# Attention and feed-forward layer on eight cores: the second softmax bound is formed at other places of the attention loop

## Chip, cores and metric

One Trainium2 chip, all eight cores, one launch. Every core runs the same program on its own share of the rows and no core talks to another. The metric is the time of the slowest core in microseconds. On each core five engines run their own instruction queues and meet at semaphores: TensorE (PE; its weight loads are PEld), VectorE (DVE), ScalarE (ACT), GpSimd (POOL) and SyncE (SP), which issues most DMA transfers.

## What is computed

One layer on x of shape (2, 4096, 2048):

```python
cq = norm(x @ w_dq); q = cq @ w_uq                      # 16 heads, 96 + 32 (rope)
ckv = norm((x @ w_dkv)[..., :128]); kr = rope(rest)      # 4 key groups, 64 + 64
scores = q @ k.T / sqrt(128)                             # causal
out = softmax(scores) @ v                                # v has 256 columns per group
x = layernorm(x + out @ w_o)
h = bitlinear(x, w_up)                                   # 8-bit rows, ternary weights
x = layernorm(x + bitlinear(relu(h) ** 2, w_down))
```

## The kernel before

A core owns 1024 rows of queries, in eight tiles of 128 (`OWN`), and keeps all keys of its sequence. The program is written in stages: projections of keys and queries, the attention loop, the output product and first layer norm, then the two feed-forward products. Only the loop matters here.

**The loop.** Query tile i and key group g make an index n = 4i + g, from 0 to 31. For each n the keys are taken in up to a few *groups* of at most 1536 columns of scores: `PAIRS` lists these 197 groups in the order in which they run. Within an n the first group is the diagonal one (four key tiles, 1280 columns), then come whole ones of 1024 or 1536 columns. Group 20 is the last of n = 7, groups 21 to 24 are n = 8, 25 to 28 are n = 9, 29 to 32 are n = 10. `LAST_OF[n]` is the last group of n.

At step k of the loop TensorE waits for the exponential of group k, issues `scores(k + 2)` (L749, with the mask's small matmuls on L752), then one small piece of work in PSUM bank 7, then `values(k)` (L773), which adds up the weighted values of n. ScalarE runs `exps(k)` (L1620) for one group after the other: exponential of the score bank, with a bias per row from the tile `negB`. It needs scores(k), and the values of group k - 3 to be done since it writes the same buffer. VectorE copies the sums of a finished n out of PSUM (`unnormed`, L1239, tile obe) and empties bank 7.

**Bank 7.** Each step has at most one such piece, by the plan `BANK7`, which `bank7_turns` draws up: `sums` (L801; VectorE then takes reciprocals in `weigh`, L1247), `spread` (L812; VectorE then scales the result in `normed`, L1252), `unit` (a piece of the product of the value and output weights, L787; VectorE's copy is L1257), and once each `qnorm` (L671) and `bound` (L684). Each piece waits until VectorE has read the bank after the one before. The planner also says at which steps VectorE sums a piece of the feed-forward weights (`SUM_AT`, L1262). From the places of units and sums follows the order of the transfers (`STREAM`) that fill the ring of buffers. GpSimd casts the output weights from this ring (L549).

**The second bound.** `negB` holds, for each row, minus a bound on its scores: largest key norm times query norm, under a root. It is formed in two parts: the first for query tiles 0 to 4 ahead of the loop, the second for tiles 5 to 7, needed from group 85 on, within it. The second goes like this:
- the norms of query tile 7 on TensorE (`norms(8)`, step 18) and their maximum on VectorE (`nred`, L1159);
- `bound_of(1)` on VectorE: maximum over key norms (L1168), a copy (L1169) and the product (L1171, tile rt);
- `root(1)` on ScalarE: Ln and Exp of half of it, each on 4 x 3 numbers (L1575, L1577). It waits for the product;
- `bound_rows(1)` on VectorE (L1176, tile ex), one instruction;
- `bound(1)` on TensorE (two small f32 matmuls, the turn of bank 7 at step `BOUND_AT`) and its copy to negB on VectorE (`bound_spread`, L1183).

Of the kernel before, what the change touches and what calls it, by code (L numbers as in the profile page):

```python
# [68 lines left out]
def attention_pairs():  # L69
    pairs = []  # L70
    for i in range(OWN):
        for g in range(NKV):
            n = i * 4 + g
            if n < SPLIT:
                runs = [([(4 * i, 0, 0, 512), (4 * i + 1, 1, 512, 384)], True),
                        ([(4 * i + 2, 2, 0, 256), (4 * i + 3, 3, 256, 128)], True)]
            else:
                runs = [([(4 * i, 0, 0, 512), (4 * i + 1, 1, 512, 384),
                          (4 * i + 3, 3, 896, 128), (4 * i + 2, 2, 1024, 256)], True)]
            kt, left = 0, -(-4 * i // 3)  # L80
            while kt < 4 * i:
                w = -(-(4 * i - kt) // left)
                runs.append(([(kt + a, 0, 512 * a, 512) for a in range(w)], False))
                kt, left = kt + w, left - 1
            for r, (tiles, diag) in enumerate(runs):
                pairs.append(Pair(n, tiles, diag, r == 0, r == len(runs) - 1))
    return pairs
# [3 lines left out]
PAIRS = attention_pairs()  # L91
# [4 lines left out]

EARLY = 2 * SPLIT
LOOP_AT = 8
QNORM_AT, BOUND_AT = 18, 23


def bank7_turns():
    turns, sum_at = {QNORM_AT: ("qnorm", 7), BOUND_AT: ("bound", 1)}, {}
    ends = {k: n for n, k in LAST_OF.items()}
    first, last = BOUND_AT + 5, len(PAIRS) - 3
    units, sums = 0, 0
    due = {k + 2: n for n, k in LAST_OF.items() if 4 <= n < 31}
    norms = [(what, n) for n in range(4) for what in ("sums", "spread")]
    for k in range(EARLY, len(PAIRS) + 4):
        if k in due:  # L110
            norms += [("sums", due[k]), ("spread", due[k])]
        goal = 64 * (k - first) / (last - first)
        seam = k - 1 in ends
        want = units < 64 and k >= first and units < goal + 2
        if k in turns:
            pass
        elif seam and want:
            turns[k] = ("unit", units)
        elif norms:
            turns[k] = norms.pop(0)  # L120
        elif want and (k - 1 not in turns or units < goal):
            turns[k] = ("unit", units)
        if turns.get(k, ("",))[0] == "unit":
            units += 1
        if k not in turns and k >= BOUND_AT - 4 and not seam and k not in ends and sums < 32 and 2 * sums < units + 6:
            sum_at[k] = sums
            sums += 1
    assert units == 64 and not norms, (units, norms)
    return turns, sum_at


BANK7, SUM_AT = bank7_turns()


# [39 lines left out]
def _write(c):  # L174
# [27 lines left out]
    with top:  # L202
# [211 lines left out]
        with nc.Block() as blk:  # L414
# [641 lines left out]
            def _(v):  # L1056
# [100 lines left out]
                def nred(r):  # L1157
                    v.wait_ge(pe1, c("pe1", "norms", r))
                    done1(v.tensor_reduce(km[0:36, r:r + 1], bank(7)[0:36, :], axis=AX.X, op=ALU.max), "nred", r)  # L1159
# [5 lines left out]
                def bound_of(b):  # L1165
                    lo, hi = BOUNDS[b]
                    own1()
                    done1(v.tensor_reduce(kmx[0:4, :], km[0:4, 0:hi], axis=AX.X, op=ALU.max))  # L1168
                    done1(v.tensor_copy(qm[0:4, lo:hi], km[32:36, lo + 1:hi + 1]))  # L1169
                    own1()  # L1170
                    done1(v.tensor_scalar(rt[0:4, lo:hi], qm[0:4, lo:hi], kmx[0:4, 0:1], None, op0=ALU.mult), "kq2", b)  # L1171

                def bound_rows(b):
                    lo, hi = BOUNDS[b]
                    v.wait_ge(act1, c("act1", "root", b))
                    done1(v.tensor_tensor(ap3(ex, 4 * lo, [[32, 4], [4, hi - lo], [1, 4]]),  # L1176
                                          ap3(rt, lo, [[8, 4], [1, hi - lo], [0, 4]]),
                                          ap3(constb, 0, [[NCB, 4], [0, hi - lo], [1, 4]]), op=ALU.mult), "bound", b)

                def bound_spread(b):  # L1180
                    lo, hi = BOUNDS[b]
                    v.wait_ge(pe1, c("pe1", "bound", b))
                    done1(v.tensor_scalar(negB[:, 4 * lo:4 * hi], bank(BOUND_BANK[b])[:, 4 * lo:4 * hi], -CSC, None,  # L1183
                                          op0=ALU.mult), "negB", b)
# [48 lines left out]
                def unnormed(n):  # L1233
                    v.wait_ge(pe2, c("pe2", "pv", LAST_OF[n]))
                    last = n - 4 if n < 28 else n - 1
                    if last >= 0:
                        v.wait_ge(pe2, c("pe2", "l", last))
                        v.wait_ge(dve2, c("dve2", "ot", last))
                    done2(v.tensor_copy(ob_of(n)[:], bank(slot_bank(n))), "o", n)  # L1239

                def weigh(n):
                    v.wait_ge(pe2, c("pe2", "l", n))
                    if n >= 2:
                        v.wait_ge(pe2, c("pe2", "bc", n - 2))
                    r0 = n % 2 * 4
                    with nc.allow_low_precision(reason="a weight of a bf16 product, rounded once"):
                        done2(v.reciprocal(rec[:, r0:r0 + 4], bank(7)[:, 0:4]), "rec", n)  # L1247

                def normed(n):
                    v.wait_ge(pe2, c("pe2", "bc", n))  # L1250
                    v.wait_ge(dve2, c("dve2", "o", n))
                    done2(v.tensor_tensor(Q4[n // 4][:, n % 4 * 512:(n % 4 + 1) * 512], ob_of(n)[:], bank(7),  # L1252
                                          op=ALU.mult), "ot", n)

                def wunit(u):
                    v.wait_ge(pe2, c("pe2", "wunit", u))
                    done2(v.tensor_copy(Wp[u // 4][:, u % 4 * 512:(u % 4 + 1) * 512], bank(7)), "wp", u)  # L1257

                def wsums(k):
                    item = ("ws", k)  # L1260
                    landed(v, item)
                    done2(v.tensor_reduce(wsum[:, k:k + 1], ring[SLOT[item]][:], axis=AX.X, op=ALU.add,  # L1262
                                          apply_absolute_value=True), "ws", k)
# [7 lines left out]
                unnormed(3)  # L1271
                o_at = {LAST_OF[n] + 1: n for n in range(4, 32)}
                for k in range(LOOP_AT, len(PAIRS) + 1):
                    if k == QNORM_AT + 2:
                        bound_of(1)
                    elif k == QNORM_AT + 4:
                        bound_rows(1)
                    if k in o_at:
                        unnormed(o_at[k])
                    what, n = BANK7.get(k, ("", 0))  # L1280
                    if what == "unit":
                        wunit(n)
                    elif what == "sums":
                        weigh(n)
                    elif what == "spread":
                        normed(n)
                    elif what == "qnorm":
                        nred(8)
                    elif what == "bound":
                        bound_spread(n)  # L1290
                    if k in SUM_AT:
                        wsums(SUM_AT[k])
# [221 lines left out]
            def _(a):  # L1514
# [97 lines left out]
                def exps(k):  # L1612
                    p_ = PAIRS[k]
                    if p_.first and p_.n in (0, 4 * FEW):
                        a.wait_ge(dve1, c("dve1", "negB", 1 if p_.n else 0))
                    a.wait_ge(pe2, c("pe2", "s", k))
                    if k >= 3:
                        a.wait_ge(pe2, c("pe2", "pv", k - 3))
                    at0 = score_col(k)
                    a.activation(E[k % 3][:, 0:p_.width], ps[:, at0:at0 + p_.width], AF.Exp, scale=CSC,  # L1620
                                 bias=negB[:, p_.n:p_.n + 1]).then_inc(act2, 1)
                    c.up("act2", "exp", k)
# [13 lines left out]
                qcopy(7)  # L1636
                for k in range(9, len(PAIRS)):
                    exps(k)
                    if k == QNORM_AT + 2:
                        root(1)  # L1640


# [185 lines left out]
```

## Time and profile before

| | |
|---|---|
| median of 3 runs | 1016.1 us (1015.78 to 1016.44) |
| the profiled execution | 1016.32 us |
| its span, slowest core (core 0) | 1014.6 us |
| spans of all cores | 1009.2 to 1014.6 us |
| TensorE busy | 943.1 us, 93% of the span |
| VectorE, ScalarE, GpSimd busy | 603.8, 495.4, 282.0 us |
| the attention loop | about 130 to 439 us |

A time in a row is microseconds from the first instruction of that core. "Idle before" in a timeline is the time for which the engine had nothing to run ahead of the row, and the arrow names what ended it. The granted clock (PEclk) is the share of TensorE's 2.4 GHz that it was given: 1.00 is 2.4 GHz, 0.50 is 1.2 GHz, and a value between them is a mean over a window that had both.

### The profile page before, as it was taken

To read this page: it belongs to the slowest core of one execution; us is meant where nothing else is said; L and a number is where in the kernel's file an instruction comes from. 1 tells how busy PE (TensorE), PEld (TensorE's weight loads), DVE (VectorE), ACT (ScalarE), POOL (GpSimd) and SP (SyncE) were. 2 spreads that over 40 slices of the span, in tenths; PEclk is the share of its full clock that TensorE was granted. 3 is DMA by queue.
4 is the path that set the end of the run, shared out by engine and by line. 5 is a ranking of instruction groups with operands and counts; after the bars stand their busy time and mean duration, and the time that the engine had idled before them with its cause. 6 is when DMAs were issued, how large, how long until landed. Compare 5 with 4: busy or idle time off the path is not lost.

```text
span 1014.6 us, 16430 instructions; the slowest of 8 cores (1009.2 to 1014.6 us)
## 1 busy us (share of the span) xinstructions
PE 943.1 (93%) x5296; PEld 475.7 (47%) x5376; DVE 603.8 (60%) x820; ACT 495.4 (49%) x561; POOL 282.0 (28%) x169
## 2 busy tenths in 40 slices
PE   1688888999999999999999999999999999999996
PEld 1566744444444444444444444444444444444444
DVE  4255654466766655238888855555568997633444
ACT  0277876899899999944351233334313650000001
POOL 3777553112212212000010222222233124322200
PEclk9899999999999999999999999999999999999998
DMA  9999925179999985558887558877738744644044
GB/s 285 340 339 329 339 96 166 34 217 308 324 296 336 335 266 180 155 177 279 277 275 278 188 186 290 273 263 264 261 142 256 241 166 128 204 166 167 1 167 166
DMA packets 32480, 232.36 MB, mean 229 GB/s; under 512 B 3600, under 2 KB 3728, under 8 KB 4496
## 3 DMA queue, kind: packets, MB, share of 16 engines
q1 hardware_dynamic: 30672, 220.82, 65.4%
q10 hardware_dynamic: 1584, 9.44, 2.6%
q0 software_dynamic: 144, 1.05, 0.3%
q8 instruction: 48, 0.79, 0.3%
q14 instruction: 32, 0.26, 0.1%
HBM read 218.71 MB, written 12.58 MB: 228 GB/s over the span
## 4 chain that ended last, share of the span: by engine, by line
PE 77%; DMA 8%; ACT 4%; DVE 4%; issue 4%; POOL 1%; SPq 0%; DVEq 0%; ACTq 0%; POOLq 0%
PE ps L925 19%; PE ps L1012 16%; PE ps L773 10%; PE ps L749 10%; PE ps L871 6%; PE ps L982 5%; DMA ring<-w_pc 5%; DMA ring<-x_pc 3%; PE ps L787 3%; PE ps L595 2%; ACT e L1620 2%; ACT kf L1553 1%; PE ps L671 1%; PE ps L1031 1%; PE ps L812 1%
## 5 line engine op out<-in xcount | busy, mean ns | idle before, releaser
L1620 ACT ACTIVATE e<-ps,negB 128x1536 bf16<-128x1536 f32 (+3 forms) x197 | 268.9, 1403 | 27.2 <-PE ps L752 13.8
L560 POOL TENSOR_SCALAR wq<-ring 128x2048 bf16<-128x2048 int32 x64 | 126.1, 1981 | 412.3 <-DVE ring L1318 201.9
L925 PE MATMUL ps<-xqA,wq 128*128 128x512 bf16 x1024 | 222.0, 379 | 1.1 <-ACT xqA L1654 1.1
L1012 PE MATMUL ps<-wq,hT 128*128 128x512 bf16 x721 | 158.2, 379 | 0.8
L925 PEld LDWEIGHTS ps<-xqA,wq 128*128 128x128 bf16 x1024 | 100.1, 98 | 121.2 <-issue 1.5
L749 PE MATMUL ps<-q,kf 128*128 128x512 bf16 (+3 forms) x568 | 150.0, 362 | 5.5 <-ACT e L1620 3.9
L773 PE MATMUL ps<-e,zt 128*128 128x512 bf16 (+3 forms) x554 | 142.8, 363 | 7.1 <-DVE obe L1239 2.1
L1012 PEld LDWEIGHTS ps<-wq,hT 128*128 128x128 bf16 x736 | 72.0, 98 | 86.8
L549 POOL CAST wob<-ring 128x2048 bf16<-128x2048 f32 x32 | 59.7, 1893 | 188.9 <-PE ps L787 183.7
L871 PE MATMUL ps<-wp,q 128*128 128x512 bf16 x500 | 111.2, 379 | 0.6
L1685 ACT ACTIVATE rl<-ps 128x512 f32<-128x512 f32 x64 | 38.2, 597 | 149.0 <-PE ps L925 132.9
L1386 DVE TENSOR_TENSOR hmx<-ps,hmx 128x512 f32<-128x512 f32 x62 | 42.8, 691 | 83.5 <-ACT rl L1685 83.4
L595 PE MATMUL ps<-wdkvb,xT 128*128 128x192 bf16 x512 | 57.4, 254 | 31.4 <-DVE wukb L1083 20.1
L749 PEld LDWEIGHTS ps<-q,kf 128*128 128x128 bf16 x576 | 55.2, 98 | 66.7 <-issue 20.6
L1728 ACT ACTIVATE mv<-mv,eps 128x1 f32<-128x1 f32 x8 | 2.4, 295 | 169.2 <-DVE mv L1503 169.2
L773 PEld LDWEIGHTS ps<-e,zt 128*128 128x128 bf16 x576 | 50.1, 98 | 59.1 <-issue 17.1
L871 PEld LDWEIGHTS ps<-wp,q 128*128 128x128 bf16 x512 | 49.7, 98 | 58.1
L498 POOL CAST xT<-ring 128x2048 bf16<-128x2048 f32 x32 | 63.4, 1981 | 40.0 <-DMA ring<-x_pc 38.1
L1262 DVE TENSOR_REDUCE wsum<-ring 128x1 f32<-128x2048 f32 x32 | 72.9, 2278 | 0.5 <-DMA ring<-w_pc 0.5
L1257 DVE CAST wp<-ps 128x512 bf16<-128x512 f32 x64 | 44.2, 691 | 37.7 <-PE ps L787 35.8
L1318 DVE TENSOR_SCALAR ring<-ring,rsdnv 128x2048 int32<-128x2048 f32 x32 | 52.1, 1637 | 16.1 <-DMA ring<-w_pc 16.1
L595 PEld LDWEIGHTS ps<-wdkvb,xT 128*128 128x128 bf16 x512 | 41.9, 101 | 37.4 <-issue 34.9
(173 smaller groups left out, 1016.5 us busy)
## 6 DMA issues: line engine op xcount, KB each, us to landing
ring<-w_pc SPq DMA_DIRECT2D x128, 1024.0 KB, 8.5
ring<-x_pc SPq DMA_DIRECT2D x32, 1024.0 KB, 13.8
ring<-wo_pc SPq DMA_DIRECT2D x32, 1024.0 KB, 9.4
out_own<-y SPq DMA_DIRECT2D x7, 1024.0 KB, 3.9
y<-x_own SPq DMA_DIRECT2D x5, 1024.0 KB, 11.0
y<-x_dram ACTq DMA_DIRECT2D x4, 1024.0 KB, 9.9
x_dram<-yt ACTq DMA_DIRECT2D x3, 1024.0 KB, 12.0
yt<-x_own SPq DMA_DIRECT2D x2, 1024.0 KB, 24.0
```

Source lines behind the costliest of these rows:

```text
L498: p.tensor_copy(xT[n % 6][:], ring[SLOT[("x", n)]][:]).then_inc(pool1, 1)
L549: p.tensor_copy(wob[n % 4][:], ring[SLOT[("wo", n)]][:]).then_inc(pool2, 1)
L560: p.tensor_scalar(wq[n % 8][:], ringi[SLOT[("wf", n)]][:], 1.0, -1.0, op0=ALU.min, op1=ALU.max).then_inc(pool4_, 1)
L595: i = e.matmul(ps[:, o_:o_ + 192], xT[n % 6][:, q_ * 512 + j * P:q_ * 512 + (j + 1) * P], wdkvb[:, dc * 192:(dc + 1) * 192], start=dc == 0 ...
L749: i = e.matmul(ps[:, at0 + o_:at0 + o_ + w], Kf[:, ko:ko + P], rhs, start=True, stop=not p_.diag)
L773: i = e.matmul(dst, zt[:, kt * P:(kt + 1) * P], E[k % 3][:, o_:o_ + w], start=p_.first and a == 0, stop=p_.last and a == len(p_.tiles) - 1)
L871: i = e.matmul(bank(k), Q4[t][:, h * P:(h + 1) * P], Wp[h][:, k * 512:(k + 1) * 512], start=h == 0, stop=h == H - 1)
L925: i = e.matmul(bank(bnk), wq[n % 8][:, k % 4 * 512 + b * P:k % 4 * 512 + (b + 1) * P], ap3(xqA, half * 4 * D + k * P, [[OWN * D, P], [D, 4 ...
L1012: i = e.matmul(bank(DOWN_BANK[oc][q]), hT[:, kb * 1024 + q * P:kb * 1024 + (q + 1) * P], wq[n % 8][:, k % 4 * 512:(k % 4 + 1) * 512], star ...
L1262: done2(v.tensor_reduce(wsum[:, k:k + 1], ring[SLOT[item]][:], axis=AX.X, op=ALU.add, apply_absolute_value=True), "ws", k)
L1318: done(v.tensor_scalar(ringi[s_][:], ring[s_][:], (rsupv if n < 32 else rsdnv)[:], None, op0=ALU.mult), "wint", n)
L1620: a.activation(E[k % 3][:, 0:p_.width], ps[:, at0:at0 + p_.width], AF.Exp, scale=CSC, bias=negB[:, p_.n:p_.n + 1]).then_inc(act2, 1)
```

## The change

The second bound's three later pieces move to later steps. The product on VectorE goes from step 20 to step 23, the root on ScalarE from behind group 20 to behind group 27, the rows on VectorE from step 22 to step 30, and the spread on TensorE (with its copy on VectorE) from step 23 to step 32. The query norms stay at step 18. A new constant `UNITS_AT = 28` keeps the start of the units at 28 and that of the weight sums at 19.

```diff
-QNORM_AT, BOUND_AT = 18, 23
+QNORM_AT, ROOT_AT, BOUND_AT = 18, 27, 32
+UNITS_AT = 28
...
-    first, last = BOUND_AT + 5, len(PAIRS) - 3
+    first, last = UNITS_AT, len(PAIRS) - 3
...
-        if k not in turns and k >= BOUND_AT - 4 and not seam and k not in ends and sums < 32 and 2 * sums < units + 6:
+        if k not in turns and k >= UNITS_AT - 9 and not seam and k not in ends and sums < 32 and 2 * sums < units + 6:
...
-                    if k == QNORM_AT + 2:
+                    if k == ROOT_AT - 4:
                         bound_of(1)
-                    elif k == QNORM_AT + 4:
+                    elif k == ROOT_AT + 3:
                         bound_rows(1)
...
                     exps(k)
-                    if k == QNORM_AT + 2:
+                    if k == ROOT_AT:
                         root(1)
```

With it the planner fills bank 7 in the steps around as follows; all other steps, the units, the weight sums and the order of the transfers are the same.

| step | 22 | 23 | 24 | 25 | 26 | 27 | 28 | 29 | 30 | 31 | 32 | 33 |
|---|---|---|---|---|---|---|---|---|---|---|---|---|
| before | spread 5 | bound | sums 6 | spread 6 | sums 7 | spread 7 | sums 8 | unit 0 | spread 8 | sums 9 | spread 9 | unit 1 |
| after | spread 5 | sums 6 | spread 6 | sums 7 | spread 7 | sums 8 | spread 8 | unit 0 | sums 9 | spread 9 | bound | unit 1 |

## Rows read from the trace of the kernel before

**Rows 1.** Spans and granted clock of the cores.
```profile
core 0: 1014.6 us, clock 0.991
...
core 2: 1012.9 us, clock 0.991
```
**Rows 2.** Windows of core 0: busy time (instructions), granted clock, DMA share, GB/s.
```profile
168.00:172.00 4.00, 3.21 (x17) 1.78 (x19) 0.26 (x2) 3.63 (x4) 0.00 (x0) 0.72 1.07 301
190.00:1014.00 824.00, 805.20 (x4050) 378.31 (x4108) 510.73 (x631) 379.94 (x364) 179.11 (x93) 1.00 0.67 224
```
**Rows 3.** Windows of core 4; engines in both: PE, PEld, DVE, ACT, POOL.
```profile
126.00:134.00 8.00, 6.22 (x43) 3.83 (x43) 5.46 (x15) 5.37 (x9) 0.00 (x0) 0.79 0.93 310
168.00:172.00 4.00, 4.00 (x32) 2.20 (x30) 1.11 (x4) 3.67 (x4) 0.00 (x0) 1.00 0.84 256
```
**Rows 4.** Waits of TensorE on core 0, 160 to 182: total, times, longest.
```profile
PE ps L749 <- ACT e L1620: 2.7, 1, 2.7
PE ps L773 <- DVE obe L1239: 0.2, 1, 0.2
```
**Rows 5.** Timeline of ScalarE, core 0: start, length, instruction, [idle before].
```profile
159.28 3.44 ACT L1620 ACTIVATE e<-ps,negB 128x1280 bf16<-128x1280 f32 x3 [1.01 <-PE ps L752]
166.61 0.20 ACT L1575 ACTIVATE rt<-rt 4x3 f32<-4x3 f32 x1 [3.90 <-DVE rt L1171]
...
167.05 4.19 ACT L1620 ACTIVATE e<-ps,negB 128x1280 bf16<-128x1280 f32 x3
...
175.88 4.05 ACT L1620 ACTIVATE e<-ps,negB 128x1536 bf16<-128x1536 f32 x3 [0.39 <-PE ps L749]
180.51 1.33 ACT L1620 ACTIVATE e<-ps,negB 128x1280 bf16<-128x1280 f32 x1 [0.59 <-PE ps L752]
```
**Rows 6.** Timeline of VectorE, core 0.
```profile
164.85 1.67 DVE L1171 TENSOR_SCALAR rt<-qm,kmx 4x3 f32<-4x3 f32 x1
...
182.84 0.69 DVE L1239 CAST obe<-ps 128x512 bf16<-128x512 f32 x1 [0.42 <-PE ps L773]
...
185.22 0.69 DVE L1252 TENSOR_TENSOR q<-obe,ps 128x512 bf16<-128x512 bf16 x1 [0.74 <-PE ps L812]
```
**Rows 7.** The product's line: ns min/median/max, first and last start, forms.
```profile
L1171 DVE TENSOR_SCALAR rt<-qm,kmx x2: 219/946/1673, 121.9 to 164.8; 4x5 f32<-4x5 f32 x1, 4x3 f32<-4x3 f32 x1
```
**Rows 8.** Timeline of GpSimd, core 0.
```profile
162.77 3.73 POOL L549 CAST wob<-ring 128x2048 bf16<-128x2048 f32 x2 [5.16 <-PE ps L671]
196.53 3.73 POOL L549 CAST wob<-ring 128x2048 bf16<-128x2048 f32 x2 [30.03 <-PE ps L787]
```
**Rows 9.** Timeline of TensorE, core 0.
```profile
165.37 0.59 PE L773 MATMUL ps<-e,zt 128*128 128x512 bf16 x2
168.63 0.81 PE L749 MATMUL ps<-q,kf 128*128 128x512 bf16 x3 [2.66 <-ACT e L1620]
...
181.81 0.25 PE L801 MATMUL ps<-onesb,obe 1*128 1x1 bf16 x4
...
184.65 0.39 PE L812 MATMUL ps<-constb,rec 128*128 128x128 bf16 x4
```
**Rows 10.** Chain that ended last, core 0: first matmul of scores(21), (25), (29).
```profile
163.18 0.21 PE ps L749
...
173.17 0.29 PE ps L749
...
179.59 0.22 PE ps L749
```
**Rows 11.** Chain of core 4: scores(23) and first matmul of scores(25).
```profile
167.62 0.81 PE ps L749 x3
...
170.56 0.30 PE ps L749
```
**Rows 12.** Chain of core 0 behind the output product.
```profile
478.28 1.90 POOL wq L560
...
481.61 15.64 DMA ring<-w_pc
```

## The prediction

> **What bounds the kernel now.** I began with the spans of all cores [rows 1]: the metric is the slowest core, and the eight lie within 5.4 us, from 1009.2 to 1014.6. The profiled execution took 1016.32 us, so 1.7 us lie around core 0's span; it stands 0.2 us above the median of 1016.1. Then the stages by window [rows 2]: from 190 us on TensorE is busy 805.2 of 824 us, at a mean clock of 1.00. That part is bound by TensorE, and what the attention loop gains or loses ahead of it passes through unless something there goes by its own time. The change lies between about 160 and 190 us.
>
> There I read the wait list, the timelines of each engine and the chain that ended last. The only large wait of TensorE is one of 2.66 us for an exponential; the list of core 0 [rows 4] repeats on all eight cores. Its course on core 0:
> - ScalarE ends the exponentials of group 20 at 159.28 + 3.44 = 162.72. Next in its queue is the root, which starts at 166.61: it waited 3.90 us for VectorE's product [rows 5].
> - VectorE runs that product at 164.85, and it takes 1.67 us [rows 6], though the same line took 0.22 us for the first bound [rows 7]. It ends at 166.52; GpSimd's two casts of the output weight run from 162.77 to 162.77 + 3.73 = 166.50 [rows 8].
> - The exponential of group 21 starts only at 167.05, and TensorE, which finished the values of step 20 at 165.37 + 0.59 = 165.96, goes on at 168.63 [rows 9].
>
> Behind it follows a second loss. The granted clock in 168 to 172 us is 0.72 on core 0 and 1.00 on core 4 [rows 2, 3]: of the two levels, 2.4 GHz and 1.2 GHz, core 0 had the lower one for part of it. From scores(23) to scores(25) core 0 needs 173.17 - 168.63 = 4.54 us, core 4 170.56 - 167.62 = 2.94 us [rows 9 to 11]. So it costs 1.60 us. The windows of the other cores show such a stretch on cores 0, 1, 3, 5, 6 and 7, and none on 2 and 4.
>
> **The change, part by part.**
>
> *The wait taken away.* ScalarE no longer has the root behind group 20. The exponential of group 21 then starts when its scores are there. Scores(21) start at 163.18; those of the later diagonal group 29 start at 179.59 and its exponential at 180.51, 0.92 us behind. So group 21 can start at 164.1, and 1.33 us later, at 165.4, it is done [rows 5, 10]. TensorE is busy until 165.96. So the whole 2.66 us go: the ends are 2.66 and, if the wait for VectorE's copy of the sums ahead of values(21) grows, 0.2 less. That copy (o 7) can start only behind the normalisation of step 20 and the end of values(20): about 166.1, so it ends at 166.8 and values(21) start at 166.95, against 166.8 for TensorE. I take 0.15 lost there.
>
> *The half clock.* It came right behind TensorE's longest idle time. With that gone I take it to be gone: 1.60 us on the six cores that had it, 0 on cores 2 and 4. The ends are 0 and 1.60.
>
> *Product at step 23.* VectorE runs its three small instructions in a place where GpSimd has nothing: its casts end at 166.50 and the next start at 196.53 [rows 8]. I take 0.22 us for the product and 0.7 us for the three with their waits. VectorE then turns to the sums of step 23, which TensorE only issues behind scores(25), so nothing waits. Were 1.67 us the instruction's own cost here, the block would take 2.1 us, the reciprocal would be some 1.45 us late, about 0.6 of it behind TensorE's need for it at step 24: this is the bound, 0.6 us. The Trainium skill (SBUF — State Buffer, Who interferes with whom) has a lock behind the 1.67 us: a VectorE tensor_scalar from SBUF to SBUF may use the port pair that it shares with GpSimd, and whoever comes second is blocked until the other's instruction ends. The two ends at 166.50 and 166.52 agree; by that rule the price is 0, without it 0.6 us.
>
> *Root at step 27.* Ln and Exp together hold ScalarE from 166.61 to 167.05, 0.44 us [rows 5]. In the new place the exponentials of groups 26 to 28 run without a gap until 175.88 + 4.05 = 179.93. Group 29 then waits for its scores until 180.51, and TensorE, whose sums of step 28 start at 181.81 with three score matmuls of at most 0.81 us ahead of them, comes to step 28, where it needs group 28, only at 181.0 [rows 5, 9]. So group 28 ends at 180.37 instead and hides the 0.44 in 0.58 us of idle time. Without that cover it would cost 0.44 us. The product is done four steps earlier, the rows of step 30 come three steps behind the root.
>
> *The spread at step 32, and the plan of bank 7.* By the planner's own rules the start of the units and of the weight sums stays where it was. The one change is that sums and spread of n = 6 to 9 go one step ahead each (sums(6) takes 23, spread(9) 31) and the bound goes to 32. The same instructions run, so TensorE's work is unchanged. What is new is neighbours: VectorE's normalisation of n = 8 now comes ahead of its copy o 9. A normalisation starts 185.22 - 184.65 = 0.57 us behind the spread's start; with the spread where sums(8) were, at 181.81, it runs 182.38 to 183.07, and o 9 started at 182.84 [rows 6, 9]. So 0.23 us is late for values(29), and I count 0.2. No DMA moves, the order of the transfer queue depends on the units and sums alone, and GpSimd's queue has no part in it. The second bound is first read by group 85, far behind step 32.
>
> **Sum.** Core 0: 2.66 + 1.60 - 0.15 - 0.2 = 3.9 us. Cores 2 and 4: 2.3 us. Spans: core 0 1014.6 - 3.9 = 1010.7, core 2 1012.9 - 2.3 = 1010.6 [rows 1]. The slowest is at 1010.7; with 1.7 around it 1012.4 against 1016.3 in the profiled execution, and 1012.2 against the median. I predict **1012.3 us**.
>
> **Rivals.**
> 1. *The clock's share doesn't come back* on the core that ends last. For it: core 4, spared behind the stall, had the lower level from 126 to 134 us for part of the time, 0.79 in the mean [rows 3], as cores 0, 2 and 5 had and the other four had not; so the same program gets such a stretch or not. Against: from 180 to 1000 us no core has one, with TensorE's idle times there all short. Only 2.3 to 2.7 us remain: 1013.6. The Trainium skill (TensorE: Matmul & The Clock Gate, What's actually happening) says that activity releases the throttle and that the window it goes by is free-running, which fits that some cores are hit and others not.
> 2. *The gain is given back later.* In the chain a stretch from 481 us on is the stream of weights from HBM [rows 12]. If that stream went by its own time, the 3.9 us would end there: 1016.1. Against: the chain comes to this stretch from GpSimd's clip at 478.28, which itself waited for work behind TensorE's, so its start moves too.
> 3. *Slower: the nine turns from 23 to 31 expose VectorE.* Each hands bank 7 over to VectorE and back, in a new order beside the copies. If each left TensorE waiting for a whole normalisation, 0.69 us [rows 6], nine would cost 6.2 us, 2.3 more than is gained: 1018.4. It decides from 0.43 us for each turn. Against: TensorE's waits for VectorE's copy in this stretch come to 0.2 us in all [rows 4].
> 4. *More than forecast*, because waits right behind the stall go too: 1011.3.
>
> **Chances and range.** Forecast 0.74 (its own range 1011.6 to 1013.0), rival 1 0.13, rival 2 0.07, rival 3 0.03, rival 4 0.03. A difference of 0.2%, 2.0 us, is about what a measurement of this kernel can tell from no change. Forecast and rivals 1 and 4 are faster by more, but rival 1 lies close to that line: 0.87 faster, 0.10 the same, 0.03 slower. The range goes from rival 4, less 0.4 for cores that differ, to rival 1 with the 0.6 us of the product: 1010.9 to 1014.2. It leaves out rivals 2 and 3 and the tails, under 2 in 10.
>
> **What would show it.** In the profile of the changed kernel: no wait of 2.66 us of TensorE near 166 us on any core; the product at 0.22 us, near 170 us; the root between groups 27 and 28 with group 29 still released by its scores; scores(21) to scores(25) in about 5.9 us on each core instead of core 0's 173.17 - 163.18 = 9.99 [rows 10]; granted clock 1.00 from 160 to 180 us on all cores. I am wrong if a wait for an exponential is back behind the root, if the clock still falls near 170 us, or if the end of the exponentials comes 4 us earlier and the span doesn't.

## The result and the profile after

The changed kernel takes 1012.7 us, the kernel before 1015.9 us in the same rounds. The ratio of their times is 0.9962, with a 95% interval of 0.9951 to 0.9973: 3.9 us less, with an interval of 2.7 to 5.0 us. The forecast was 1012.3 us, 3.8 us below 1016.1. (The medians are over all runs; the ratio leaves out those in which one die was disturbed, two of the changed kernel's eight, and the median of its other six is 1012.5 us.)

The spans of all eight cores come down, by 1.6 to 6.5 us. Cores 0 and 2, against [rows 1]:

```profile
core 0: 1011.0 us, clock 0.992
...
core 2: 1006.4 us, clock 0.994
```

ScalarE on core 0 (start, length, instruction, idle before), against [rows 5]:

```profile
159.83 3.44 ACT L1621 ACTIVATE e<-ps,negB 128x1280 bf16<-128x1280 f32 x3 [1.01 <-PE ps L753]
164.66 5.45 ACT L1621 ACTIVATE e<-ps,negB 128x1280 bf16<-128x1280 f32 x4 [1.39 <-PE ps L753]
...
172.21 2.97 ACT L1621 ACTIVATE e<-ps,negB 128x1536 bf16<-128x1536 f32 x2 [0.26 <-PE ps L750]
175.07 0.19 ACT L1576 ACTIVATE rt<-rt 4x3 f32<-4x3 f32 x1
...
175.49 1.11 ACT L1621 ACTIVATE e<-ps,negB 128x1024 bf16<-128x1024 f32 x1
176.82 1.33 ACT L1621 ACTIVATE e<-ps,negB 128x1280 bf16<-128x1280 f32 x1 [0.21 <-PE ps L753]
```

Behind group 20 ScalarE now waits only for TensorE's scores, 1.39 us, and runs groups 21 to 24 in one piece from 164.66. The root stands between groups 27 and 28 and waits for nothing; the idle time ahead of group 29 has shrunk from 0.59 to 0.21 us and is still ended by the scores.

VectorE's product and the row that follows later, against [rows 6], and GpSimd's cast, against [rows 8]:

```profile
170.28 0.22 DVE L1172 TENSOR_SCALAR rt<-qm,kmx 4x3 f32<-4x3 f32 x1
...
180.78 0.15 DVE L1177 TENSOR_TENSOR ex<-rt,constb 4x12 f32<-4x12 f32 x1
```
```profile
163.33 3.73 POOL L550 CAST wob<-ring 128x2048 bf16<-128x2048 f32 x2 [5.24 <-PE ps L672]
```

The product takes 0.22 us, 3.2 us behind the end of the casts at 167.06, and ScalarE takes it up 4.6 us after its end.

TensorE on core 0, its waits from 160 to 192 us (total, times, longest) against [rows 4], and its timeline where it had stood still, against [rows 9]:

```profile
PE ps L774 <- DVE rec L1248: 0.9, 2, 0.6
```
```profile
165.93 0.59 PE L774 MATMUL ps<-e,zt 128*128 128x512 bf16 x2
166.36 0.81 PE L750 MATMUL ps<-q,kf 128*128 128x512 bf16 x3
...
167.92 0.49 PE L774 MATMUL ps<-e,zt 128*128 128x384 bf16 x3 [0.57 <-DVE rec L1248]
```

The wait of 2.7 us for an exponential is gone from the lists of all eight cores: scores(23) follow values(20) at once. What is left is a short wait ahead of values(21), which need VectorE's copy of the sums of n = 7. It is given as 0.57 us, but one of the four matmuls has no record, so it is nearer to 0.35 us.

The clock, against [rows 2], and the first matmuls of scores(21), (25) and (29) in the chain, against [rows 10]:

```profile
168.00:172.00 4.00, 4.00 (x32) 2.26 (x32) 1.30 (x5) 3.43 (x3) 0.00 (x0) 1.00 0.97 371
```
```profile
163.74 0.21 PE ps L750
...
169.71 0.22 PE ps L750
...
175.90 0.22 PE ps L750
```

From scores(21) to scores(25) it is now 5.97 us on core 0, against 9.99.

For the experiments I use one interval of each core: from the first matmul of the query norms (step 18) to the start of group 33's exponential. It has all that was moved in it, except the spread itself: TensorE's two matmuls of the bound ran within it at step 23 and now run at step 32, just behind it. In the kernel before it is 23.40 us on cores 2 and 4, whose clock stayed up, and 24.76 to 25.00 us on the six others; in the changed kernel it is 20.89 to 20.91 us on all eight. So within it 2.50 us are gained where the clock was up before, and 4.1 us on core 0. To the start of group 37's exponential, which counts the spread in both kernels, it is 29.86 against 27.40 us on core 4, a gain of 2.46 us, and 31.45 against 27.41 us on core 0, 4.04 us.

### The profile page after: what moved, and what is told of

It is laid out like the page before. It is cut to its first block, busy times and chain, and to the rows that moved or that the text cites. A ratio compares the mean times of both kernels' runs of the same rounds, so it can differ in the third digit from the quotient of the medians.

```text
span 1011.0 us, 16431 instructions; the slowest of 8 cores (1006.0 to 1011.0 us)
## 1 busy us (share of the span) xinstructions
PE 943.4 (93%) x5297; PEld 476.9 (47%) x5376; DVE 598.2 (59%) x820; ACT 495.6 (49%) x561; POOL 280.7 (28%) x169
## 4 chain that ended last, share of the span: by engine, by line
PE 78%; DMA 6%; DVE 6%; issue 4%; ACT 4%; POOL 1%; SPq 0%; DVEq 0%; ACTq 0%; POOLq 0%
PE ps L926 19%; PE ps L1013 16%; PE ps L774 10%; PE ps L750 10%; PE ps L872 6%; PE ps L983 5%; DMA ring<-x_pc 3%; DMA ring<-w_pc 3%; PE ps L788 3%; PE ps L596 2%; ACT kf L1554 1%; ACT e L1621 1%; PE ps L672 1%; PE ps L654 1%; PE ps L1032 1%
## 5 line engine op out<-in xcount | busy, mean ns | idle before, releaser
L1431 DVE SCALAR_TENSOR_TENSOR y<-ps,srow,y 128x512 f32<-128x512 f32 x31 | 23.2, 747 | 61.4 <-PE ps L1013 59.1
```

## Experiments

The table has that interval for each kernel, of the cores at full clock from 164 to 184 us and of those that had some of the lower level, TensorE's wait for an exponential in it, and how many of the eight cores had the lower level there.

| kernel | interval, full clock | interval, lower level | TensorE waits | cores at lower level | time, ratio to before |
|---|---|---|---|---|---|
| before | 23.40 | 24.76 to 25.00 | 2.7 | 6 | 1015.9 |
| changed | 20.90 | | 0 | 0 | 1012.7, 0.9962 |
| e1_late_casts | 21.95 | | 1.2 | 0 | 1013.3, 0.9972 (0.9961 to 0.9983) |
| e2_root_late_only | 21.60 | | 0 | 0 | 1012.8, 0.9966 (0.9953 to 0.9979) |
| e3_spread_late_only | 23.40 | 24.86 to 24.99 | 2.7 | 5 | 1016.1, 1.0000 (0.9990 to 1.0010) |
| e4_product_close | 22.04 | | 1.0 | 0 | 1013.8, 0.9976 (0.9966 to 0.9985) |
| e5_hold_3us | 21.78 | | 1.0 | 0 | 1013.0, 0.9970 (0.9957 to 0.9983) |
| e6_hold_4us | 22.98 | 24.49 to 24.58 | 2.2 | 7 | 1016.0, 1.0000 (0.9990 to 1.0011) |
| e7_square_first | 20.90 | | 0 | 0 | 1012.6, 0.9967 (0.9953 to 0.9981) |
| e8_no_root | 20.90 | | 0 | 0 | 1012.5, 0.9962 (0.9947 to 0.9977) |
| e9_hold_12 | 22.38 | | 1.6 | 0 | 1016.6 in one run, beside one of 1018.7 of the kernel before |
| e10_hold_20 | | 26.02 to 27.29 | 4.0 | 8 | 1019.2 in one run, beside the same 1018.7 |

### The casts kept away from the product

```diff
 # kernel before, ahead of the cast n == 2 of the output weights
                         p.wait_ge(pe1, c("pe1", "norms", NCH))
+                        p.wait_ge(pe2, c("pe2", "pv", 25))
```

> The kernel before, with GpSimd's second pair of output-weight casts held back until the values of group 25, so that no cast runs beside the product. Root, product and spread stay at their old places. Theory (the casts held up the product for about 1.45 us of its 1.67): the product takes 0.22 us, ScalarE's wait for it falls from 3.90 to about 2.45 us, TensorE's from 2.66 to about 1.2 us, scores(21) to scores(33) from 22.5 us on core 0 (20.9 on core 4) to 19.4 where the clock stays up; 1013.5 to 1014.5 in all. Rival (1.67 us is the instruction's own cost behind a fresh copy): product 1.67 us, waits and time as before, 1016.

The product's line (ns min/median/max) and the waits of core 0:

```profile
L1172 DVE TENSOR_SCALAR rt<-qm,kmx x2: 217/218/219, 122.0 to 163.7; 4x5 f32<-4x5 f32 x1, 4x3 f32<-4x3 f32 x1
```
```profile
ACT rt L1576 <- DVE rt L1172: 2.4, 1, 2.4
PE ps L750 <- ACT e L1621: 1.2, 1, 1.2
```

With nothing else changed, the product takes 0.22 us in its old place, and the interval is 21.95 us: exactly the 1.45 us shorter by which the product was. That the casts held it up is shown. The rival, a cost of its own, has fallen. On top of it no core's clock fell behind the shorter idle time, so this alone brought 2.8 us in the ratio (1.7 to 4.0), where the whole change has 3.9; the times of the two overlap, their intervals of 21.95 and 20.90 us don't. The Trainium skill (SBUF — State Buffer, Who interferes with whom) says that the engine which comes second to the shared ports waits for the other's whole instruction; the trace agrees, with 1.67 us beside the cast and 0.22 us without.

### Only the root late

```diff
 # changed kernel
-                    if k == ROOT_AT - 4:
+                    if k == QNORM_AT + 2:
                         bound_of(1)
```

> The changed kernel with the product moved back to step 20, beside the casts; root, rows and spread at their new places. Theory (only that ScalarE waits in its queue costs): the product takes 1.67 us again and nobody waits for it; VectorE's normalisation at step 20 is 1.5 us late and holds values(21) by up to 1.2 us, so 1012.7 to 1014. Rival (the product's place is the gain): most of the 3.3 us are lost, 1015.5 to 1016.

VectorE on core 0:

```profile
163.40 0.15 DVE L1169 TENSOR_REDUCE kmx<-km 4x1 f32<-4x8 f32 x1
...
163.85 1.67 DVE L1172 TENSOR_SCALAR rt<-qm,kmx 4x3 f32<-4x3 f32 x1
165.44 0.67 DVE L1253 TENSOR_TENSOR q<-obe,ps 128x512 bf16<-128x512 bf16 x1
166.03 0.67 DVE L1240 CAST obe<-ps 128x512 bf16<-128x512 f32 x1
```

The product takes 1.67 us again, nobody waits for it, and the interval is 0.70 us longer than in the changed kernel, since VectorE's normalisation starts 4.83 us behind the query norms instead of 4.10, and the copy for values(21) behind it (I had allowed up to 1.2). So of the 2.50 us, taken in this order, 1.80 come from the root's and the rows' new place and 0.70 from the product's. The first line shows that not every small instruction beside a cast is held up: GpSimd's pair of casts runs from 161.77, and this reduction from SBUF to SBUF starts within the first of them and takes 0.15 us, as it does elsewhere.

### Only the spread late

```diff
 # changed kernel: product, root and rows back at steps 20, 20 and 22
-                    if k == ROOT_AT - 4:
+                    if k == QNORM_AT + 2:
                         bound_of(1)
-                    elif k == ROOT_AT + 3:
+                    elif k == QNORM_AT + 4:
                         bound_rows(1)
...
-                    if k == ROOT_AT:
+                    if k == QNORM_AT + 2:
                         root(1)
```

> The changed kernel with product, root and rows moved back to steps 20, 20 and 22; only the spread at step 32 and the plan of bank 7 are new. Theory: the plan is worth nothing, the 3.9 us wait of ScalarE and the 2.66 us wait of TensorE are back, 1015.5 to 1016.5. Rival (the new order of sums and spreads gives part of the gain): 1014 to 1015.

```profile
ACT rt L1576 <- DVE rt L1172: 3.9, 1, 3.9
PE ps L750 <- ACT e L1621: 2.7, 1, 2.7
```

Both waits are back, and the interval is that of the kernel before to 0.01 us. Groups 25 to 29 take 0.16 us less, and the bound's matmuls have left that stretch; 29 to 33 take 0.16 us more. With the spread counted, to group 37's exponential, it is 29.90 us at full clock against 29.86. So the new order in bank 7 gives nothing and costs 0.04 us by itself. The lost clock is back as well, on five of eight cores.

### The product right ahead of the root

```diff
 # changed kernel
-                    if k == ROOT_AT - 4:
+                    if k == ROOT_AT:
                         bound_of(1)
```

> The changed kernel with the product at step 27, right where ScalarE comes to the root, in a place without casts. Theory (distance between product and root is what matters): ScalarE waits about 2.4 us for a product of 0.22 us behind group 27, TensorE about 1.3 us (2.4 + 0.44 less the 1.05 us by which it comes later than group 28), 1013.5 to 1015.5, the upper end where the clock falls too. Rival (the late place hides it because groups there are wide, or only the casts made the wait): no wait above 0.5 us, time as the changed kernel, 1012.7.

ScalarE on core 0, and TensorE's wait:

```profile
175.16 0.20 ACT L1576 ACTIVATE rt<-rt 4x3 f32<-4x3 f32 x1 [1.60 <-DVE rt L1172]
```
```profile
PE ps L750 <- ACT e L1621: 1.0, 1, 1.0
```

Without any cast near it the root waits 1.60 us: VectorE comes to its step 27 only behind TensorE's pieces of the steps ahead. I had 2.4 us for it, from the old place; the groups here are wider, which would put ScalarE's own arrival later, but that wasn't tried. The interval is 1.14 us longer than in the changed kernel. So the distance between product and root is a cause by itself, beside the casts; the rival is out.

### ScalarE held by something else

```diff
 # changed kernel; 10, 14, 12 and 20 times in e5, e6, e9 and e10
                     if k == ROOT_AT:
                         root(1)
+                    if k == 20:
+                        for _ in range(10):
+                            a.wait_ge(act1, c.now("act1"))
+                            done1(a.activation(rt[0:4, 0:5], onesf[0:4, 0:5], AF.Exp))
```

> The changed kernel with ten added exponentials on 4 x 5 numbers, each waiting for the one before, on ScalarE behind group 20: a hold of about 10 x 0.30 = 3.0 us with nothing of the bound in it. Theory: TensorE idles about 1.3 us ahead of scores(23); whether the clock falls behind it is open, 1014.0 if it stays up, 1015.6 if it falls for as long as before. Rival (the old loss was the product's or the turn's and not ScalarE's queue): the added work hides, 1012.7.

> The same with fourteen added exponentials, a hold of about 4.3 us as long as the old wait and root together. Theory (ScalarE's queue alone makes the loss): TensorE idles about 2.7 us, most cores then show granted clocks under 1.00 between 168 and 172 us and lose 1.6 us more, and the time is that of the kernel before, 1015.5 to 1016.7. Rival: the clock stays up, 1015.2 at most; or the hold hides, 1012.7.

Core 0 of e5, then of e6:

```profile
162.10 2.89 ACT L1645 ACTIVATE rt<-onesf 4x5 f32<-4x5 f32 x10
...
164.92 1.33 ACT L1621 ACTIVATE e<-ps,negB 128x1280 bf16<-128x1280 f32 x1
```
```profile
161.72 4.09 ACT L1645 ACTIVATE rt<-onesf 4x5 f32<-4x5 f32 x14
165.74 2.76 ACT L1621 ACTIVATE e<-ps,negB 128x1280 bf16<-128x1280 f32 x2
```

Windows of e6, core 0 and then core 3 (PE, PEld, DVE, ACT, POOL busy, granted clock, DMA share, GB/s):

```profile
168.00:172.00 4.00, 3.70 (x19) 1.98 (x20) 1.13 (x5) 3.05 (x3) 0.00 (x0) 0.57 0.96 252
```
```profile
168.00:172.00 4.00, 4.00 (x35) 2.09 (x33) 1.49 (x6) 3.68 (x4) 0.00 (x0) 1.00 0.99 373
```

Ten of them leave TensorE idle for 1.0 us, no clock falls, and the interval is 0.88 us longer. Fourteen, 1.2 us more of a hold, give 2.2 us of idle time and the lower level on seven of eight cores; the gain in time is gone (ratio 1.0000), with nothing of the bound in it. This shows both parts of the loss: the hold of ScalarE's queue makes TensorE wait, and the clock falls behind a wait that is long enough. The cores with the lower level lose 1.51 to 1.60 us against core 3. I had left open what 3 us of a hold would do to the clock; it stayed up, and my time for that, 1014.0, was a little high. Both idle times came out shorter than the 1.3 and 2.7 us that I had expected.

> The changed kernel with twelve added exponentials behind group 20. The holds of ten and fourteen left TensorE idle for 1.0 and 2.2 us; this one should leave 1.6 us. With 1.0 to 1.2 us no core's clock fell, with 2.2 to 2.7 us most did. Theory A (any longer idle time raises the chance): some of the eight cores show a granted clock under 1.00 from 168 to 176 us, one to six. Theory B (there is a length below which none falls, and it lies above this): none, and the interval from the query norms to group 33's exponential is 22.4 us on all eight cores.

> The changed kernel with twenty added exponentials, a hold of about 6 us, so TensorE idles about 4.1 us. Theory A: all eight cores run behind it at the lower clock, and each loses the 1.60 us of before once. Theory B: the stretch at the lower clock grows with the idle time, and the loss with it, to 2.4 us or more.

TensorE's wait in e9, core 0, then a window of e10 on core 1:

```profile
PE ps L750 <- ACT e L1621: 1.6, 1, 1.6
```
```profile
172.00:176.00 4.00, 4.00 (x24) 2.05 (x23) 1.12 (x4) 1.80 (x3) 0.00 (x0) 0.62 0.05 18
```

With 1.6 us of idle time no core of eight falls, as that run's theory B had it. With 4.0 us all eight do. At full clock e5, e9 and e6 lie at 20.75 us plus their idle time (21.78, 22.38 and 22.98 with 1.0, 1.6 and 2.2), so e10 would be at about 24.75; six cores are 1.3 to 1.5 us above that and cores 1 and 2 are 2.5 us above. The mean granted clock from 164 to 184 us is 0.91 on the six, the same as where it fell in the kernel before, and 0.83 on the two: they had the lower level for twice as long. So the loss did not grow step by step with the idle time; of the two theories for this run, A holds for six cores and B for two.

### No root

```diff
 # changed kernel; the bound of query tiles 5 to 7 keeps its square
                     exps(k)
-                    if k == ROOT_AT:
-                        root(1)
...
-                    v.wait_ge(act1, c("act1", "root", b))
+                    if b == 0:
+                        v.wait_ge(act1, c("act1", "root", b))
+                    else:
+                        own1()
```

> The changed kernel without the root of the second bound (Ln and Exp left out, so the bound of query tiles 5 to 7 is the square of what it should be). Theory (the root at step 27 is hidden in ScalarE's idle time ahead of group 29): same as the changed kernel within 0.2 us, scores(21) to scores(33) 18.4 us. Rival (the root costs its 0.44 us there): 18.0 us and 1012.3.

```profile
174.75 1.33 ACT L1624 ACTIVATE e<-ps,negB 128x1280 bf16<-128x1280 f32 x1 [0.52 <-PE ps L753]
```

Group 29 starts where it did, 14.65 us behind the query norms in both kernels, and its idle time is 0.52 us without and 0.21 us with the root. The interval is 20.90 us in both. The root costs nothing in its new place, and no version that handles it better can gain there.

### One wait more at the loop's start

```diff
 # changed kernel, ScalarE ahead of the loop
                 keys(6)
+                ksquare(6)
                 squares(7)
...
-                ksquare(6)
```

> The changed kernel with one thing more, at the loop's start: ScalarE squares the keys of tile 6 ahead of its five sums of squares of tile 7 instead of behind them. TensorE idles 2.25 us there for it and runs at the lower clock for a while behind. Theory: the idle time ahead of the norms goes, but part comes back ahead of the transposes of tile 7, which need those sums; 0.5 to 2 us gained, 1010.7 to 1012.2. Rival: the sums of tile 7 end later and nothing is gained, 1012.7 or up to 1 us more.

1012.6 us: no difference to the changed kernel. TensorE's waits on core 0:

```profile
PE ps L669 <- ACT sqA L1529: 1.9, 1, 1.9
PE ps L611 <- DVE cqb L1119: 1.7, 1, 1.7
```

On five cores, core 0 among them, one wait of about 2.2 us has become two, of 1.9 and 1.6 to 1.7 us; on cores 2, 3 and 4, whose clock fell behind the first, it is 1.9 us alone and the norms behind it ran at the lower level. In this one profile fewer cores had the lower level from 126 to 134 us, three against seven, and the query norms began at 161.1 us in the mean over the cores in both. The rival was right that nothing is gained: on the five cores the transposes of tile 7 give back what the key norms gain. No kernel tried here beats the changed one.

## Why the prediction was right

*The bound.* TensorE sets the time behind the loop, and the gain passes through. On core 0 the last exponential starts 271.6 us behind the query norms, against 275.5, 3.9 us less, and the span is 3.6 us shorter, as the query norms started 0.55 us later in this execution. Rival 2, a gain given back at the weight stream, did not occur.

*The wait taken away.* Forecast 2.66 less 0.15 for VectorE's copy: 2.51. Measured to group 25's exponential at full clock, 10.96 against 8.46 us: 2.50. TensorE's own wait ahead of values(21), which I took for 0.15, is about 0.35 us, but of this some 0.2 were there before.

*The half clock.* Forecast to go on the six cores that had it, for 1.60 us each. None of the eight has it; by the interval it had cost 1.36 to 1.60 us, 1.59 on core 0. The experiments make the link: none of 48 cores with 0 to 1.6 us of idle time in e1, e2, e4, e5, e8 and e9 fell, and 18 of 24 with 2.2 or 2.7 us did, in e3, e6 and the kernel before. Rival 1 did not occur in this place.

*The product.* Forecast 0.22 us, with a bound of 0.6 us if the 1.67 us were its own: 0.22 us on each core, and e1 names the cast as the reason.

*The root.* Forecast hidden: group 29's idle time took it, and e8 has it at 0.00 us.

*The plan of bank 7.* This is the term that was off. I counted 0.2 us lost ahead of values(29), from a copy o 9 that is 0.23 us late. On core 4 that copy starts 0.94 us behind values(28), against 0.85 before, and values(29) start 1.77 us behind them, against 1.69: less than 0.1 us lost. Groups 29 to 33 take 0.16 us more in all (6.25 against 6.09), groups 25 to 29 take 0.16 us less (6.19 against 6.35), and e3, which has the plan alone, costs 0.04 us to group 37. So the full-clock gain was 2.46 us where I had 2.3, and core 0's 4.04 where I had 3.9. Rival 3, waits for VectorE in each turn, did not occur: its waits come to 0.9 us on two turns by the list, less by what has no record.

*The sum.* With the plan's term at 0.04 us it would have been 1012.1; the measured median is 1012.7, 0.4 above the forecast, or 0.2 by the median of 1012.5. That the forecast lies nearer than this sum is luck. Part of what is between may lie ahead of the change: from 126 to 134 us seven cores had some of the lower level in the profiled execution of the changed kernel and four in that of the kernel before. How much of the difference that is wasn't tried, and all of it is within the interval of 2.7 to 5.0 us.

## What to carry to other kernels

A tiny instruction in the queue of a busy engine costs what the queue waits for, not what it takes: here 0.4 us of root stopped 3.9 us of exponentials. Put the producer several steps ahead of the consumer, the consumer ahead of idle time that something else ends, and keep a small product of VectorE like this one away from long casts of GpSimd. e2 shows that the root's place alone helps and e1 that the casts' place alone does; e4 shows what the missing distance costs. Then count what TensorE's clock does behind the wait: shortening it from 2.7 to 1.2 us took core 0's interval from 24.98 to 21.95 us, twice the difference.

## What the runs showed of the hardware

- A product of 4 x 3 numbers took 1.67 us beside a GpSimd cast and 0.22 us without one, on every core and in each kernel. A reduction of 4 x 8 numbers that began within a cast took 0.15 us.
- Between 160 and 185 us, behind idle times of TensorE of up to 1.6 us, the granted clock stayed at 1.00 on all cores; behind 2.2 us it fell on seven of eight, behind 2.7 us on six and five of eight, behind 4.0 us on all. At the loop's start it fell behind 1.9 us on three of eight cores (e7), and behind 2.0 to 2.3 us on four of eight in the kernel before and seven of eight in the changed one. One fall cost 1.3 to 1.6 us, and after 4.0 us two cores lost 2.5 us. Which cores are spared changes from kernel to kernel. The Trainium skill (TensorE: Matmul & The Clock Gate, What's actually happening) calls the window that the gate looks at free-running, and that the same idle time hits some cores and spares others fits it.
- At full clock the interval of 21 us repeats to 0.02 us over eight cores, and over the two kernels that should have it alike (changed and e8), while whole runs differ by over 1 us. A change of 0.2 us, far below what the time can tell, can be read there.
